# Key products and the shared expert of a two-layer transformer kernel, moved between banks

**Profiler page.** The page is one execution under the profiler, slowest core; times in us unless marked ns, Lnnn a source line. Parts: engine busy times, 40 slices in busy tenths (PEclk is TensorE's granted clock), DMA queues, the critical chain, the costliest instruction groups (busy, mean ns, idle before and its releaser), DMA issues.

```text
span 1452.1 us, 20877 instructions
## 1 busy us (share of the span) xinstructions
PE 1164.1 (80%) x6836; PEld 698.7 (48%) x6836; DVE 833.0 (57%) x2040; ACT 498.8 (34%) x1129; POOL 639.8 (44%) x708
## 2 busy tenths in 40 slices
PE   2777776786548998399999999999971699999990
PEld 1344555454325665245556465465451355555550
DVE  3488889888531222425647756566364356656564
ACT  1324333333314554023343333433420244443440
POOL 0378888888643455412234334533336022232221
PEclk8889988887878999559999978999875799999995
DMA  7666755546126222201101011100112511111105
GB/s 282 160 149 140 168 121 126 141 125 145 33 63 234 66 71 61 67 22 41 36 17 52 23 45 57 32 21 20 30 32 59 176 34 35 36 35 40 31 21 181
DMA packets 96047, 117.28 MB, mean 81 GB/s; under 512 B 11176, under 2 KB 81320, under 8 KB 92984
## 3 DMA queue, kind: packets, MB, share of 16 engines
q1 hardware_dynamic: 86984, 97.46, 24.8%
q0 software_dynamic: 8704, 17.97, 3.8%
q10 hardware_dynamic: 256, 0.53, 0.1%
HBM read 85.35 MB, written 32.17 MB: 81 GB/s over the span
## 4 chain that ended last, share of the span: by engine, by line
PE 46%; DVE 5%; issue 3%; DMA 1%; POOL 1%; SPq 1%; ACT 1%; another core or an unknown queue 1%; DVEq 1%; POOLq 0%; ACTq 0%
PE bank L1955 9%; PE bank L2197 4%; PE bank L1941 4%; PE bank L2094 4%; PE bank L2140 3%; PE bank L1965 3%; PE bank L2147 2%; PE bank L2166 2%; PE bank L2106 2%; PE bank L2177 2%; PE bank L1949 2%; PE bank L2179 2%; PE bank L2162 1%; PE bank L2211 1%; DVE rows L970 1%
## 5 line engine op out<-in xcount | busy, mean ns | idle before, releaser
L1154 POOL DMA_INDIRECT slots<-pay,slot x128 | 135.2, 1056 | 76.3 <-issue 66.4
L1169 POOL DMA_INDIRECT y<-region,xin x80 | 77.0, 963 | 196.6 <-ACT region L1525 175.9
L1955 PE MATMUL bank<-wgl,rows 128*128 x288 | 139.0, 605 | 5.8 <-ACT rows L1508 5.8
L970 DVE TENSOR_REDUCE rows<-bank 128x4 f32<-128x512 f32 x128 | 79.5, 684 | 91.7 <-PE bank L2094 82.4
L1508 ACT ACTIVATE rows<-bank 128x256 f32<-128x256 f32 x216 | 81.5, 385 | 103.3 <-PE bank L1949 100.4
L1169 POOL DMA_INDIRECT y<-hh,region x64 | 61.4, 960 | 121.9 <-ACT hh L1525 107.3
L727 DVE TENSOR_TENSOR rows<-bank,w0uv 128x512 f32<-128x512 f32 x72 | 49.7, 692 | 95.7 <-PE bank L1955 72.5
L1644 ACT ACTIVATE w0uv<-bank 128x512 f32<-128x512 f32 x128 | 66.1, 602 | 99.4 <-PE bank L2147 94.1
L1192 POOL TENSOR_TENSOR region<-region 128x512 f32<-128x512 f32 x64 | 92.8, 1463 | 14.9 <-DVE region L857 13.8
L719 DVE TENSOR_TENSOR rows<-region,bank 128x256 f32<-128x256 f32 x72 | 30.3, 422 | 118.5 <-ACT region L1513 73.5
L1949 PEld LDWEIGHTS bank<-consts,rows 128*128 128x128 f32 x432 | 57.9, 142 | 73.9 <-issue 58.1
(11 more groups left out here) (319 smaller groups left out, 2529.9 us busy)
## 6 DMA issues: line engine op xcount, KB each, us to landing
region<-vrdram SPq DMA_DIRECT2D x16, 1024.0 KB
region<-vrdram SPq DMA_DIRECT2D x32, 512.0 KB, 6.7
xin<-slots SPq DMA_DIRECT2D x80, 65.0 KB
region<-slots SPq DMA_DIRECT2D x64, 65.0 KB
wgl<-in_wgl SPq DMA_DIRECT2D x1, 4096.0 KB
rows<-y SPq DMA_DIRECT2D x8, 512.0 KB, 4.2
wgl<-y SPq DMA_DIRECT2D x8, 512.0 KB, 7.6
xres<-x SPq DMA_DIRECT2D x12, 256.0 KB, 2.3
```

What stands on the lines that cost most here:

```text
L970: V.tensor_reduce(maxg[:, t, g * QD:g * QD + HG], bank[g].rearrange("p (h k) -> p h k", h=HG), axis=AX, op=ALU.max).then_inc(S["c_mx"], 1)
L1154: p.indirect_dma_start(io["slots"], bass.IndirectOffsetOnAxis(ap=slot_of(l, b)[:, k, t:t + 1], axis=0), pay_of(l, b)[:, k, t, :], None).th ...
L1169: p.indirect_dma_start(io["y"], bass.IndirectOffsetOnAxis(ap=xins[par][:, h, k, P + 1:P + 2].bitcast(U32), axis=0), bYs[par][:, h, k, :], ...
L1955: ins = M(bank[k][:, :], bT[:, k, tile(c)], wgl[:, bass.ds(ex_of[h][k], 1), c, :].squeeze(1), start=c == 0, stop=c == FC - 1)
```

**Old kernel.**

- median of 3 runs: 1453.9 us (1451.61 to 1471.38)
- the profiled execution: 1453.9 us, span 1452.1 us
- busy over the span: PE 1164.1, VectorE (DVE) 833.0, ScalarE (ACT) 498.8, GpSimd (POOL) 639.8 us
- busy from 200 to 240 us: PE 33.36, DVE 35.25, ACT 15.53, POOL 32.32 us of 40; granted clock 0.83
- busy from 240 to 280 us: PE 28.79, DVE 35.33, ACT 15.86, POOL 35.18 us of 40; granted clock 0.83
- one copy of a 128x512 tile on ScalarE (L1388, from 100 to 260 us): 597 ns on average

**Task.**

```python
def step(state, inp):
    r_t, k_t, v_t, w_t = inp
    state = state * jnp.exp(w_t)[..., None] + k_t[..., None] * v_t[..., None, :]
    o_t = jnp.einsum('bhkv,bhv->bhk', state, r_t)
    return (state, o_t)
...
def _swiglu(x, wg, wu, wd):
    return jax.nn.silu(x @ wg) * (x @ wu) @ wd
...
out = _swiglu(xf, sWg, sWu, sWd)
```

**Patch.** Keys go through bank 2 into SBUF as before and are then copied by ScalarE into bank 4. A unit's product reads the keys from bank 4 and writes bank 1; the scan reads bank 1 and writes the rows in SBUF. To free banks 1 and 4, the first transposes, value, key and decay share bank 2, the decision goes to bank 3, and both halves of the shared expert and its result go through bank 0, one after the other. The gate stands earlier on VectorE and ScalarE.

```diff
             def unit(b, j):
 
                 if j == 0:
-                    v.wait_ge(S["a_kS"], b + 1)
+                    v.wait_ge(S["a_kS"], 2 * b + 2)
                     v.wait_ge(S["a_dec"], b + 1)
                 if j in GROUPS:
                     v.wait_ge(S[f"ld_u{group(j)}"], 32 * (b + 1))
-                V.tensor_tensor(vrow[:, j, :], kSs[b % 2], vrow[:, j, :], ALU.mult).then_inc(S["a_kv"], 1)
+                if b or j:
+                    v.wait_ge(S["a_scan"], b * DH + j)
+                V.tensor_tensor(bank[1], bank[4], vrow[:, j, :], ALU.mult).then_inc(S["a_kv"], 1)
                 v.wait_ge(S["a_kv"], b * DH + j + 1)
-                V.tensor_tensor_scan(out=vrow[:, j, :], data0=decs[b % 2], data1=vrow[:, j, :], initial=0.0,
+                V.tensor_tensor_scan(out=vrow[:, j, :], data0=decs[b % 2], data1=bank[1], initial=0.0,
                                      op0=ALU.mult, op1=ALU.add).then_inc(S["a_scan"], 1)
...
             def shared_product(b, c):
 
-                v.wait_ge(S["b_su"], b * FC + c + 1)
+                v.wait_ge(S["b_uv"], b * 2 * FC + 2 * c + 2)
...
-                V.tensor_tensor(a_sb[:, c, :], s_sb[:, c, :], bank[1][:, :], ALU.mult).then_inc(S["b_a"], 1)
+                V.tensor_tensor(a_sb[:, c, :], s_sb[:, c, :], bank[0][:, :], ALU.mult).then_inc(S["b_a"], 1)
...
                 if ok(c):
                     router(0, c, ROUTE_EPS, 1)
+                if ok(a):
+                    gate(a)
...
-                if ok(a):
-                    gate(a)
             recurrent_rows(step)
...
+            def key_bank(b):
+                a.wait_ge(S["a_kS"], 2 * b + 1)
+                if b:
+                    a.wait_ge(S["a_scan"], b * DH)
+                A.activation(bank[4], kSs[b % 2], ACT.Copy).then_inc(S["a_kS"], 1)
...
                 if ok(i):
                     squares(i)
+                if ok(a):
+                    key_bank(a)
...
             def first_T(b):
                 if b:
-                    t_.wait_ge(S["a_kS"], b)
+                    t_.wait_ge(S["a_tz"], b)
                 t_.wait_ge(S["a_xh1"], b + 1)
-                transposes(bank[4], xha).then_inc(S["a_tr"], 1)
+                transposes(bank[2], xha).then_inc(S["a_tr"], 1)
 
             def decide(b):
                 t_.wait_ge(S["a_hT"], b + 1)
-                M(bank[4][:, :], wa0[:, W_DD, :], hT[:, 0:T], start=True, stop=True).then_inc(S["a_dd"], 1)
+                if b:
+                    t_.wait_ge(S["a_gs"], b)
+                M(bank[3][:, :], wa0[:, W_DD, :], hT[:, 0:T], start=True, stop=True).then_inc(S["a_dd"], 1)
...
             def key(b):
-                t_.wait_ge(S["a_A"], 2 * b + 2)
-                mixed(bank[4], W_K, 2, "a_k")
+                t_.wait_ge(S["a_vS"], b + 1)
+                mixed(bank[2], W_K, 2, "a_k")
 
             def decay(b):
-                t_.wait_ge(S["a_vS"], b + 1)
+                t_.wait_ge(S["a_kS"], 2 * b + 1)
                 mixed(bank[2], W_W, 3, "a_z")
...
+            def up_gate(c, k):
+
+                t_.wait_ge(S["a_h2T"], c + 1)
+                if k:
+                    t_.wait_ge(S["b_a"], c * FC + k)
+                elif c:
+                    t_.wait_ge(S["b_x"], c)
+                M(bank[0][:, :], wsh[:, tile(k)], h2T, start=True, stop=True).then_inc(S["b_uv"], 1)
+
             def up(c, k):
 
-                t_.wait_ge(S["a_h2T"], c + 1)
-                if c or k:
-                    t_.wait_ge(S["b_a"], c * FC + k)
-                M(bank[0][:, :], wsh[:, tile(k)], h2T, start=True, stop=True)
-                M(bank[1][:, :], wsh[:, F + k * P:F + (k + 1) * P], h2T, start=True, stop=True).then_inc(S["b_uv"], 1)
+                t_.wait_ge(S["b_su"], c * FC + k + 1)
+                M(bank[0][:, :], wsh[:, F + k * P:F + (k + 1) * P], h2T, start=True, stop=True).then_inc(S["b_uv"], 1)
```

More of the change, by code:

```diff
@@ L1371, in modulate_first @@
                     a.wait_ge(S["a_A"], 2 * b)
-                A.activation(hT[:, 1:T + 1], bank[4][:, :], ACT.Identity, scale=col(0, 1, b), bias=col(0, 0, b)).then_inc(S["a_hT"], 1)
+                A.activation(hT[:, 1:T + 1], bank[2][:, :], ACT.Identity, scale=col(0, 1, b), bias=col(0, 0, b)).then_inc(S["a_hT"], 1)
             def decide(b):
                 a.wait_ge(S["a_dd"], b + 1)
-                A.activation(tT, bank[4][:, :], ACT.Tanh).then_inc(S["a_t"], 1)
+                A.activation(tT, bank[3][:, :], ACT.Tanh).then_inc(S["a_t"], 1)
                 a.wait_ge(S["a_t"], 2 * b + 1)
@@ L1393, in key @@
                     a.wait_ge(S["a_scan"], (b - 1) * DH)
-                A.activation(kSs[b % 2], bank[4][:, :], ACT.Copy).then_inc(S["a_kS"], 1)
+                A.activation(kSs[b % 2], bank[2][:, :], ACT.Copy).then_inc(S["a_kS"], 1)
+            def key_bank(b):
[3 more added lines that the diff above has]
+                A.activation(bank[4], kSs[b % 2], ACT.Copy).then_inc(S["a_kS"], 1)
             def decay(b):
@@ L1415, in silu @@
             def silu(c, k):
-                a.wait_ge(S["b_uv"], c * FC + k + 1)
+                a.wait_ge(S["b_uv"], c * 2 * FC + 2 * k + 1)
                 A.activation(s_sb[:, k, :], bank[0][:, :], ACT.Silu).then_inc(S["b_su"], 1)
@@ L1434, in shared @@
                 a.wait_ge(S["b_y"], c + 1)
-                A.activation(Xs[c % 2].rearrange("p t d -> p (t d)"), bank[6][:, :], ACT.Copy).then_inc(S["b_x"], 1)
+                A.activation(Xs[c % 2].rearrange("p t d -> p (t d)"), bank[0][:, :], ACT.Copy).then_inc(S["b_x"], 1)
             def modulate_second(b):
@@ L1439, in modulate_second @@
                 if b:
-                    a.wait_ge(S["b_uv"], b * FC)
+                    a.wait_ge(S["b_uv"], b * 2 * FC)
                     a.wait_ge(S["a_lg"], b)
@@ L1466, in step @@
                     decay(a)
+                    gate_tanh(a)
                 if ok(c):
@@ L1478, in step @@
                     norm_second(b)
-                if ok(a):
-                    gate_tanh(a)
-                if ok(b):
                     modulate_second(b)
@@ L1784, in value @@
             def value(b):
-                if b:
-                    t_.wait_ge(S["a_tz"], b)
                 t_.wait_ge(S["a_A"], 2 * b + 2)
@@ L1790, in reception @@
             def reception(b):
-                if b:
-                    t_.wait_ge(S["a_gs"], b)
                 t_.wait_ge(S["a_A"], 2 * b + 2)
@@ L1816, in accumulate @@
                 ins.then_inc(S["a_acc"], 1)
-            def up(c, k):
-                t_.wait_ge(S["a_h2T"], c + 1)
-                if c or k:
-                    t_.wait_ge(S["b_a"], c * FC + k)
-                M(bank[0][:, :], wsh[:, tile(k)], h2T, start=True, stop=True)
-                M(bank[1][:, :], wsh[:, F + k * P:F + (k + 1) * P], h2T, start=True, stop=True).then_inc(S["b_uv"], 1)
+            def up_gate(c, k):
[5 more added lines that the diff above has]
+                M(bank[0][:, :], wsh[:, tile(k)], h2T, start=True, stop=True).then_inc(S["b_uv"], 1)
+            def up(c, k):
+                t_.wait_ge(S["b_su"], c * FC + k + 1)
+                M(bank[0][:, :], wsh[:, F + k * P:F + (k + 1) * P], h2T, start=True, stop=True).then_inc(S["b_uv"], 1)
             def down(c):
-                t_.wait_ge(S["q_f"], c * Q_STEPS + NT + 3)
                 t_.wait_ge(S["b_a"], (c + 1) * FC)
                 t_.wait_ge(S["a_swg"], c + 1)
-                M(bank[6][:, :], ident, Xs[c % 2].rearrange("p t d -> p (t d)"), start=True, stop=False, skip_group_check=True)
+                M(bank[0][:, :], ident, Xs[c % 2].rearrange("p t d -> p (t d)"), start=True, stop=False, skip_group_check=True)
                 for k in range(NT):
                     for f in range(FC):
-                        ins = M(bank[6][:, tile(k)], a_sb[:, f, tile(k)], swg[:, f, :], start=False,
+                        ins = M(bank[0][:, tile(k)], a_sb[:, f, tile(k)], swg[:, f, :], start=False,
                                 stop=k == NT - 1 and f == FC - 1, skip_group_check=True)
@@ L1866, in first_logits @@
                 if b:
-                    t_.wait_ge(S["b_x"], b)
+                    t_.wait_ge(S["q_f"], (b - 1) * Q_STEPS + NT + 3)
                 logits(0, b).then_inc(S["a_lg"], 1)
@@ L1876, in step @@
                 if ok(c):
+                    up(c, 0)
                     rank(0, c)
@@ L1888, in step @@
                 if ok(c):
-                    up(c, 1)
+                    up_gate(c, 1)
                 if ok(i):
@@ L1894, in step @@
                     accumulate(i, 4)
+                if ok(c):
+                    up(c, 1)
                 if ok(m):
@@ L1910, in step @@
                     first_logits(b)
-                    up(b, 0)
+                    up_gate(b, 0)
                 if ok(m):
```

**Estimate beforehand.** GpSimd's chain was taken to set the pace of layer 0's attention, with VectorE holding it up. Savings of 8 us on VectorE and 46 us on GpSimd, less a third or so, gave about 33 us net: 1420 us, range 1390 to 1447.

**Effect.** New time over old: 0.9765, so faster.

The changed kernel takes 1426.36 us (median of 12 runs, 1413.99 to 1439.91), the kernel before 1463.24 us in the same session (12 runs, 1449.53 to 1479.7). The ratio is 0.9765, 95% interval 0.9723 to 0.9808: about 34 us less on 1453.9 us. The interval runs from 1.9 to 2.8% less time. The ratio is taken over the fast runs alone, those within 1.5% of the fastest of the same kernel, so it is not quite the ratio of the two medians.

The account below looks back on a forecast made before the run.

Parts of the forecast that it names:

- GpSimd's share: Layer 0's attention: GpSimd saves 0.72 us for each of eight product-scan pairs, 5.8 us per batch, 46 us over eight batches.
- The reading behind the 0.72 us: GpSimd's small multiply L1135 takes 0.20 us beside a quiet VectorE, 0.92 us when a scan runs, ending with it.
- The deduction: Filling batches, GpSimd's waits on VectorE and new serial chains through banks 0 and 2 take back a third or so.
- VectorE's direct saving: Layer 0's attention: 64 key products each save 0.13 us by reading one input from a bank, 8 us in all.
- GpSimd's chain sets the pace: Layer 0's attention: GpSimd's chain ends L630 and so sets the batch pace, so most of its saving counts.
- The extra key copy on ScalarE: Costs about 0.6 us on ScalarE, falls beside the head variance on VectorE, so it should be hidden.
- The rival, TensorE stalling at each reuse of banks 0 and 2: In-order TensorE waits for ScalarE; four new handoffs of about 1 us per batch eat the whole gain, leaving 1452 us.

**Why the prediction was right in its time, and where a step missed.**

The kernel before takes 1453.9 us; 1420 us (1390 to 1447) was forecast, and the change measures 0.9765 of before (0.9723 to 0.9808), about 34 us less where 33 to 34 were forecast.

The main cause, shown: in the kernel before, VectorE's key products and scans had both inputs in SBUF, and they and GpSimd's instructions held each other up. With one input in a bank, the same 42 GpSimd instructions of a batch row take 29.74 us in place of 36.47 us, and the row 37.96 us in place of 44.39 us. When only the two instructions' operands were put back on SBUF and all else of the change stayed, the kernel took 1468.65 us, 1.0118 times the kernel before (1.002 to 1.0216): the whole gain hangs on the operands.

- **GpSimd's share was foreseen as the larger one, and was under-sized.** The forecast took 0.72 us for each of the eight product-scan pairs of a row, 5.8 us a row and 46 us in all. A steady row shows 6.73 us less GpSimd time, and up to the expert tables behind the attention the same 333 GpSimd instructions took 286.25 us before and 232.28 us after, 54.0 us less.
- **The reading behind the 0.72 us was loose, its size was not.** It is the difference of two durations of one small GpSimd multiply, 0.92 us beside a scan and 0.20 us "beside a quiet VectorE". VectorE was not quiet there: at 210.06 us a product was just ending (210.18 us) and a scan about to begin (210.22 us). But 0.20 us is what the multiply takes unhindered: in the changed kernel the eight of the form that took 0.92 us take 201 ns each.
- **The deduction was about right, and the close total is partly luck.** "A third or so" of the gain, some 15 us of 46, was to be lost to filling rows and to the new serial chains. Of the 54.0 us, 40.9 us arrived at the end of the attention stage, so 13 us, a quarter, were lost; from 111.60 to 150.51 us, ahead of the steady rows, GpSimd saved 8.79 us and the row 4.96 us, while in the two rows that follow nearly all of it arrived (6.72 and 6.70 us, 6.73 and 6.43 us). Another 4 us went in stages that the change doesn't touch. The term that was 8 us too small and these losses offset each other. The forecast's sum doesn't close by itself either: two thirds of 46 us are 31 us, two thirds of 46 and 8 us are 36 us, and its 33 us lie between.
- **The total carries a spread that the stage doesn't.** The untouched stretch from the first table scan to the second took between 694.0 and 719.3 us in the six traces, with the same code. It was shortest in the kernel before; whether that is chance is open.
- **VectorE's direct saving was counted too narrowly.** 8 us were forecast from the product alone. The 64 products did save 8.4 us (829 to 697 ns, means over 60 to 380 us), but the scans, at 1494 and 1300 ns in their two groups, saved another 11.3 us at 1220 ns, and the router's five small instructions L630 to L636 fell from 7.2 to 3.4 us a row. The means of the scan stood in the trace beside those of the product and were not used.
- **That GpSimd's chain sets the pace was not tested by itself.** For it speak that the row shrank by about GpSimd's saving (6.43 and 6.73 us) and that the long holds of VectorE end with GpSimd's run. But GpSimd was busy for 36.47 of a row's 44.39 us and VectorE for 39.37 us, holds included, and both fell.
- **The router's small instruction L630 lasted 8.20 us before, and the forecast read that as ending with GpSimd's run of products, which is right. But the hold doesn't belong to L630.** It falls on whichever VectorE instruction loses to GpSimd's run of products: on the scan (8.37 us) with both put back, on the router's next two instructions (5.53 and 2.84 us) with only the product relieved, on the product (5.51 us) with only the scan relieved. With both relieved no product or scan is held (700 and 1221 ns at most); the router's instructions last 1.20 us at most in the row looked at, and 3.07 us at most over the stretch (L632).
- **That the product and the scan make one pair was more than a manner of counting.** With the product alone relieved the kernel measured 1.0054 times before (1.0011 to 1.0097); with the scan alone 0.9808 (0.9754 to 0.9862), and its attention stage won only 20.7 to 23.6 of the 40.9 us.
- **The extra key copy on ScalarE is hidden, as forecast.** In the row looked at, the head variance on VectorE ends at 190.12 us and the next unit starts at 190.10 us, with no wait noted. It adds 8 ScalarE instructions of about 0.61 us.
- **The rival, TensorE stalling at each reuse of banks 0 and 2, did not come in that size.** The waits exist. From 60 to 380 us TensorE's matmuls wait 9.9 us for copies out of bank 2 (5.7 us ahead of L1791, 4.2 us ahead of the first transposes, L1739) and 5.8 us in bank 0's chain (3.1 us ahead of L1836, 2.7 us ahead of L1842). That makes 15.7 us, where the rival needed four waits of 1 us per row, 32 us, on the path. The order and hand-offs as a whole cost about 1%, the 1.0118 above, where the collision is left in; what they cost once it is gone was not measured by itself.

The Trainium skill, page "SBUF — State Buffer", section "Who interferes with whom", has the port pair of VectorE and GpSimd as an exclusive lock that the first to issue keeps for its whole instruction. For a single pair of instructions the traces agree: in the kernel before, a scan that starts at 62.33 us, beside a GpSimd product that ends at 63.41 us, lasts 2172 ns: about the rest of that product and its own 1224 ns. For a run they show more: VectorE's instruction can be held through seven of GpSimd's in a row.

**What to carry to other kernels.**

Where VectorE and GpSimd are both busy, look for VectorE instructions with two SBUF inputs, and compare their shortest and longest durations; the scan with its minimum of 1224 ns and maximum of 2172 ns was colliding here, and its partner paid as well. Moving one input of each to a bank can pay for an extra ScalarE copy and for hand-offs on TensorE, but relieve all the instructions of a chain: here the product alone gave nothing in the total, and the scan alone about half of what the attention stage won (20.7 to 23.6 of 40.9 us). Where a tiny instruction lasts several us, don't mend that instruction: find what runs on the other engine for just that long.

**What the runs showed that was not expected.**

A VectorE instruction may wait through several GpSimd instructions. The router's L630 waited in the kernel before through seven of them, from 183.64 to 191.84 us (8.20 us). GpSimd's timeline before shows the first five; two more products follow without a gap, to 191.82 us:

```profile
183.74 1.25 POOL L1230 TENSOR_TENSOR rows<-rows 128x512 f32<-128x512 f32 x1
184.96 3.70 POOL L1192 TENSOR_TENSOR region<-region 128x512 f32<-128x512 f32 x3
188.63 0.72 POOL L1204 TENSOR_TENSOR rows<-wshd,wgl 128x256 f32<-128x256 f32 x1
```

In the changed kernel VectorE's waits end near the boundaries between them. The timeline of VectorE after, beside GpSimd's L1194 x3 from 206.56 to 210.27 us:

```profile
208.40 0.67 DVE L630 SCALAR_TENSOR_TENSOR rsm<-rsm,ex 128x4 f32<-128x4 f32 x1
209.10 1.19 DVE L632 TENSOR_SCALAR rsm<-rsm 128x4 f32<-128x4 f32 x1
210.33 0.18 DVE L633 RECIPROCAL rsm<-rsm 128x4 f32<-128x4 f32 x1
210.54 0.44 DVE L634 TENSOR_TENSOR rsm<-rsm,ex 128x4 f32<-128x4 f32 x1
211.01 1.20 DVE L636 COPY pay<-rsm 128x8 f32<-128x8 f32 x1
```

L630 ends at 209.07 us, close to the second boundary of the three products (206.56 plus two thirds of 3.71 is 209.03 us), and L632 at 210.29 us, where the three end. Why a wait ends at the next boundary in one case and only at the end of the run in another was not found; no run here isolates it.

The collision reaches GpSimd's indirect DMA instructions too: with scans of two SBUF inputs and relieved products they took 1393 ns on average, and 1029 ns with both relieved, over 60 to 380 us.

Two SBUF inputs are not the only form that is held up. The router's L632, which reads one SBUF tensor of 128x4, lasted 5.53 us beside GpSimd's run in the kernel with the product alone relieved, and 170 ns at its shortest; L636, a copy, took up to 1.87 us in the changed kernel and 175 ns at its shortest.
